# Dealing the passes over w_out unevenly over the sets of the value and gate stage

**Profiler page.** One profiled execution on the slowest core, in us unless ns is written; L12 is line 12 of the kernel. 1 busy time (PEld: TensorE's weight loads), 2 busy tenths in 40 slices (PEclk: granted clock), 3 DMA queues, 4 the chain that ended last, 5 costly groups with the idle time before them and its releaser, 6 DMA issues.

```text
span 3045.8 us, 38015 instructions; the slowest of 8 cores (3022.7 to 3045.8 us)
## 1 busy us (share of the span) xinstructions
PE 2688.7 (88%) x12049; PEld 1197.8 (39%) x12080; DVE 1917.0 (63%) x2015; ACT 1638.9 (54%) x1964; POOL 511.9 (17%) x364
## 2 busy tenths in 40 slices
PE   3545521899999999999999999999999999999998
PEld 1112210344444444444444444444444444444443
DVE  3688986778777787768777777776452332432421
ACT  2677874666767766678888888886010100100000
POOL 1222100323222223223222222220000000000000
PEclk8777755899999999999999999999999999999999
DMA  9999999788788877788899898987962342342430
GB/s 317 328 318 317 329 328 341 214 222 213 216 214 229 215 214 226 208 215 232 236 231 240 227 243 230 234 229 222 277 201 86 112 138 83 120 129 83 129 99 28
DMA packets 264965, 645.38 MB, mean 212 GB/s; under 512 B 17920, under 2 KB 165424, under 8 KB 239680
## 3 DMA queue, kind: packets, MB, share of 16 engines
q1 hardware_dynamic: 173232, 523.29, 59.8%
q10 hardware_dynamic: 88608, 101.21, 11.9%
q0 software_dynamic: 2928, 18.44, 1.6%
HBM read 540.63 MB, written 102.24 MB: 211 GB/s over the span
## 4 chain that ended last, share of the span: by engine, by line
PE 63%; DVE 11%; DMA 10%; issue 8%; ACT 6%; SPq 1%; ACTq 1%; DVEq 0%; POOL 0%; POOLq 0%
PE pvg L668 35%; PE pvg L732 25%; DMA ring<-wgvt 5%; DVE wop L1021 3%; ACT ring L1411 2%; PE pvg L761 2%; DMA ring<-xq 1%; DVE sg L1042 1%; DVE ub L1054 1%; DMA ringb<-wgvt 1%; ACT sn L1430 1%; DVE stk L841 1%; SPq L513 1%; ACT ring L1266 1%; DVE Mx L1069 1%
## 5 line engine op out<-in xcount | busy, mean ns | idle before, releaser
L668 PE MATMUL pvg<-q,wop 128*128 128x512 f16 x4096 | 948.7, 380 | 7.6 <-ACT sn L1430 4.1
L1587 POOL TENSOR_SCALAR ring<-ring,wsc 128x1024 f32<-128x1024 f32 x254 | 419.1, 1654 | 1251.1 <-DMA ring<-wgvt 1104.0
L668 PEld LDWEIGHTS pvg<-q,wop 128*128 128x128 fp8e4 x4096 | 400.4, 98 | 494.3 <-issue 16.4
L1430 ACT COPY sn<-pvg 128x512 f32<-128x512 f32 x512 | 294.5, 582 | 281.0 <-PE pvg L668 247.1
L732 PE MATMUL pvg<-qob,Tb 128*128 128x512 fp8e4 x1920 | 417.2, 379 | 1.7 <-DMA qob<-qo_sp 1.7
L1504 ACT ACTIVATE pvg<-Ta 128x2048 f32<-128x2048 f32 x15 | 28.2, 1882 | 696.8 <-DVE Ta L1194 696.8
L668 PE MATMUL pvg<-Ta,wop 128*128 128x512 f16 x1536 | 362.8, 379 | 10.8 <-ACT sn L1430 10.0
L668 PE MATMUL pvg<-Tb,wop 128*128 128x512 f16 x1536 | 364.1, 380 | 1.4 <-ACT sn L1430 1.4
L732 PEld LDWEIGHTS pvg<-qob,Tb 128*128 128x128 bf16 x1920 | 188.0, 98 | 228.8 <-issue 3.4
L1042 DVE TENSOR_TENSOR sg<-pvg,sn 128x1024 f32<-128x1024 f32 x128 | 156.7, 1224 | 175.2 <-PE pvg L668 118.0
L1194 DVE SCALAR_TENSOR_TENSOR Ta<-pvg,c2c,Ta 128x2048 f32<-128x2048 f32 x15 | 35.2, 2350 | 347.4 <-PE pvg L732 347.4
(11 more groups left out here) (189 smaller groups left out, 2891.4 us busy)
## 6 DMA issues: line engine op xcount, KB each, us to landing
ring<-woutT SPq DMA_DIRECT2D x256, 512.0 KB, 5.8
ring<-wgvt SPq DMA_DIRECT2D x252, 512.0 KB, 7.5
ringb<-wgvt SPq DMA_DIRECT2D x67, 1024.0 KB, 10.4
u_sp<-ub ACTq DMA_DIRECT2D x128, 512.0 KB, 6.4
ring<-u_sp SPq DMA_DIRECT2D x128, 512.0 KB, 7.6
ring<-wgvt SPq DMA_DIRECT2D x61, 1024.0 KB, 10.4
res<-xn ACTq DMA_DIRECT2D x16, 1024.0 KB, 13.2
qo_sp<-qo_t ACTq DMA_DIRECT2D x128, 128.0 KB, 7.6
```

Source lines behind the costliest of these rows:

```text
L668: r = e.matmul(o, w[:, k * 128:(k + 1) * 128], m[:, k * TS:(k + 1) * TS], start=(first and k == 0), stop=(k == 7), skip_group_check=not first)
L1430: e.copy(out=snap_of(i), in_=bank(1 - n % 2, b)).then_inc(s_sn, 1)
L1587: e.tensor_scalar(out=a, in0=a, scalar1=wsc[:, 1:2], scalar2=MAGIC, op0=ALU.mult, op1=ALU.add).then_inc(s_ts, 1)
```

**Old kernel.**

- median of 3 runs: 3047.08 us (3043.47 to 3047.51)
- profiled execution: 3047.34 us, span 3045.8 us (cores 3022.7 to 3045.8)
- TensorE busy: 2688.7 us, 88% of the span
- VectorE busy: 1917.0 us, 63%
- ScalarE busy: 1638.9 us, 54%
- mean DMA rate: 212 GB/s

**Task.**

```python
def _weight_quant(w):
    scale = 1.0 / jnp.maximum(jnp.mean(jnp.abs(w)), EPS)
    return jnp.clip(jnp.round(w * scale), -1.0, 1.0) / scale

def _bitlinear(x, w):
    return jnp.einsum('bsd,od->bso', _act_quant(x), _weight_quant(w))

x = layernorm(x + selective_scan_ffn(x, ...))          # 8 x 2048 x 2048
h = x * rsqrt(mean(x * x) + EPS) * w_norm
value, gate = split(_bitlinear(h, w_gv), 2)            # w_gv: 16384 x 2048
u = value * silu(gate)
out = layernorm(x + x + _bitlinear(u, w_out))          # w_out: 2048 x 8192; the residual is x
```

**Change tried.**

`out_jobs` says how many halves of w_out a set takes: six in each even set until all 128 are summed (sets 0 to 42, the last one two), then three in each even set from 44, and 3, 3 and 2 in the sets 124 to 126. The first third of a set's halves, rounded up, stands after the p7 copy and the others after the u2 copy. The loads are put in the same order, and the mean is taken in set 43, not 63.

```diff
+ABS_SETS = 44
+
+def out_jobs(n):
+    if n >= NSET - 4:
+        return (3, 3, 2, 0)[n - NSET + 4]
+    if n % 2:
+        return 0
+    if n == ABS_SETS - 2:
+        return 2 * HC - 6 * (ABS_SETS // 2 - 1)
+    return 6 if n < ABS_SETS else 3
...
-        for i in range(4):
-            if s in (0, 2) or jp == HC // 2 - 1:
-                if o < 4 * HC:
-                    seq.append(("out", o))
-                    o += 1
-            elif jp + 1 < HC // 2:
-                seq.append(("gv", jp + 1, GATE if s == 1 else VAL, i))
+        for i in range(out_jobs(n)):
+            seq.append(("out", o))
+            o += 1
+        if s in (1, 3) and jp + 1 < HC // 2:
+            seq += [("gv", jp + 1, GATE if s == 1 else VAL, i) for i in range(4)]
...
-                if n == 2 * HC // 2:
+                if n == ABS_SETS:
                     e.wait_ge(s_ord, 1)
...
-                if n == HC - 1:
+                if n == ABS_SETS - 1:
 
                     e.wait_ge(s_ored, 1)
...
-            if n == HC - 1:
+            if n == ABS_SETS - 1:
                 mean_out()
...
-        def job(n, i):
+        def jobs(n, part):
+
             jp, s = divmod(n, 4)
-            if s in (0, 2) or jp == HC // 2 - 1:
+            k = out_jobs(n)
+            first = (k + 2) // 3
+            for i in range(first) if part == 0 else range(first, k):
                 o = n_o[0]
                 if o < 2 * HC:
                     abs_out(o)
-                elif o < 4 * HC:
+                else:
                     tern_out(o - 2 * HC)
-                else:
-                    return
                 n_o[0] += 1
-            elif jp + 1 < HC // 2:
-                tern(jp + 1, GATE if s == 1 else VAL, i)
+            if s in (1, 3) and jp + 1 < HC // 2:
+                for i in (0,) if part == 0 else (1, 2, 3):
+                    tern(jp + 1, GATE if s == 1 else VAL, i)
...
-                job(n, 0)
+                jobs(n, 0)
                 through(n - 1, 1)
...
-                job(n, 0)
-            job(n, 1)
-            job(n, 2)
-            job(n, 3)
+                jobs(n, 0)
+            jobs(n, 1)
```

**Estimate beforehand.** The prediction took TensorE to bound the kernel where the change acts, idling in ternary sets for ScalarE's late PSUM copies: 3047 less 13 plus 1 to 2 gives 3035 us, range 3028 to 3046.

**Outcome.** Run time stayed within half a per cent, down by 0.28%.

The change makes the kernel faster by 0.28%: the ratio to the kernel before is 0.9972, with a 95% interval of 0.9962 to 0.9982. On the 3047.08 us of before that is about 3038.5 us; the undisturbed runs took 3032.4 to 3042.1 us, and runs that the chip's slower state disturbed are left out of this comparison. The profiled execution took 3042.13 us, with a span of 3040.6 us on its slowest core, core 4, which was also the slowest before.

The account below looks back on a forecast made before the run.

Parts of the forecast that it names:

- The gain: Ternary sets: two halves instead of three after the third copy, 2.4 us less, remove nearly all TensorE idle time, about 13 us.
- a delay of 1 us: End of the ternary stage: the last half moves one set later, which may delay the output product's first loads by 1 us.
- The hand-over of the mean: Between summing and making w_out ternary: the 2.5 us hand-over only moves earlier.
- The cost, the term that was mis-sized: Sum sets: loads rising from 216 to about 260 GB/s and the first set's two more halves cost 1 to 2 us.
- ScalarE holds: Sum sets: four sums after the third copy take about 5 us, less than 7.3 us for three ternary halves.
- The strongest way to the other side: Even sum sets: the sixth half, loaded once the first is freed, lands late; 22 sets lose 0.8 us each, 3052 us.

**Why the prediction was right, and which term was off.**

The main cause of the outcome: with three halves to a set ScalarE's copies of PSUM banks come in time and TensorE no longer waits in the sets that make w_out ternary (8.5 us of idle time a core before from 1400 to 2080 us, 0.1 us after); and more than half of what that and its neighbours win is paid back in the sets that only sum w_out, mostly because the half for a set's sixth sum can be asked for only when the first sum has freed one of the ring's five slots (TensorE's idle time there rose from 1.6 to 10.1 us a core). By the count of matmuls 17.5 us are won and 10.6 us lost; the spans fell by 7.0 us and the time by about 8.5 us, a ratio of 0.9972 (0.9962 to 0.9982). The forecast was 3035 us, 12 us faster, from 3028 to 3046; 3038.5 us is inside. That it came so near is partly luck: gain and cost were both put too low (13 against 17.5 us, 1 to 2 against 10.6 us), and the two errors cancel in part.

- **The gain.** The prediction held that a burst of three ternary halves after the third copy makes the fourth copy late, and that two halves there remove nearly all of the idle time, about 13 us. The mechanism held: no wait on ScalarE is left from 1400 to 2090 us on the slowest core, where there were 22 with 12.0 us in all. The size was a little low. On the slowest core 70 more matmuls fit in from 1400 to 2080 us, 15.1 us. Over all cores the count gives 11.6 us there and 5.9 us more around it, 3.1 of them in the last sets, where I had feared a delay of 1 us. The hand-over of the mean, taken as 2.5 us that only moves, fell to 1.6 us on the slowest core.
- **The cost, the term that was mis-sized.** The prediction said that four sums after the third copy take about 5 us, so "ScalarE holds", and allowed 1 to 2 us for the heavier loads and the first set. ScalarE's work does hold: with 132 sum passes but only four loads to a set TensorE waited 2.5 us a core. The loads don't come in time. The sixth half of a set can be asked for only after the first sum has freed a slot; in one set it was issued at 909.9 us and landed at 917.6, 7.7 us later, while the next four sums and ScalarE's other work covered 5.5 us; in a costlier one it took 12.1 us. The cost was 10.6 us by the count, not 1 to 2. Both parts of the term were too small together: TensorE's waits rose from 1.6 to 3.8 us a core in the first set and from nothing to 6.2 us in the later ones.
- **The strongest way to the other side** was this very one: the sixth half late in every even set, 0.8 us each, 3052 us. On the slowest core its total came true, 16.0 us in 15 waits, 3.1 of them in the first set. The half was late in every set there, by 1.3 to 6.7 us, but most of that ScalarE could hide from TensorE: four waits of 1.7 to 3.1 us came up to 705 us, and from 770 us on only six of 0.2 to 0.8 us, 3.0 us in all. It didn't turn the result, since the gain was larger than the 13 us set against it (on that core the counts give 18.7 us lost and 19.8 won) and the waits on the other cores were shorter (5.2 to 12.6 us). It had a sound mechanism and deserved a term in the sum.
- **Depth or rate.** The prediction put the danger of the loads as a rise from 216 to about 260 GB/s. With a sixth slot until the last sum, and everything else the same, the loads of the same core ran at 263 GB/s (253 with five slots), TensorE's waits fell from 10.0 to 4.4 us a core and the kernel reached a ratio of 0.994 (0.9925 to 0.9956). In the sets behind the first they fell from 6.2 to 0.4 us, so there it was the depth. In the first set, whose six loads start with the stage, they stayed (3.8 and 3.9 us); nothing was tried against those.
- **The two parts.** With the sums left at four to a set (40 of the 128 halves left out) the ternary dealing alone gave 0.9931 (0.9919 to 0.9944), the most seen here. With the sums at six and four ternary halves to a set the kernel stood at 0.9993 (0.9981 to 1.0005). I had expected 1.002 to 1.0035 there, since I took the ternary waits for as large as before; they were 7.0 and not 9.9 us a core, and why is open. The last sets, free of w_out there, also won 5.0 us by the count, where I had allowed up to 3.

TensorE's busy time understated what was at stake: from 1400 to 2080 us 8.4 us of idle time went, but 53.8 more matmuls fitted in, 11.6 us. The Trainium skill, "Perfetto Trace Analysis", Identifying the Most-Contended Engine, says that the busy share of matmuls is not a good measure of how close a kernel is to the roofline, because pipelined instructions look smaller in the trace. It doesn't speak of sizing a gain; this case's rows agree in so far as the count moved more (11.6 us) than the idle time did (8.4 us).

**What to carry to other kernels.**

When work is dealt in larger bursts, count the slots of the ring that feeds it as well as the engine's time: the item whose load must wait for the first item of the same burst is late as soon as the rest of the burst is shorter than issue to landing (here 5.5 against 7.7 us). What that costs is a second question: ScalarE stood idle 63.3 us on one core for such halves, and TensorE 16.0 us. An idle buffer can be that slot: the output buffer of the next phase took the loss away in all sets but the first. And count matmuls per stretch beside the busy time when a gain or a loss is to be sized.

**What the hardware showed beyond that.**

A load's time from issue to landing grew with the traffic. The table has the medians from 560 to 1000 us, averaged over the eight cores, of a 512 KB half of w_out, a 512 KB half of w_gv and the 512 KB store of the gated product:

| | GB/s a core | w_out | w_gv | store |
|---|---|---|---|---|
| before | 220 | 5.4 | 6.6 | 4.8 |
| the change | 257 | 6.3 | 8.7 | 7.0 |
| with the sixth slot (loads into the five old ones) | 262 | 7.6 | 9.0 | 8.4 |

The rate isn't all: with the sixth slot the cores lay between 260 and 264 GB/s, and their medians for w_out between 6.4 and 9.3 us; and six sums to a set with five slots, on the same occasion, gave 256 GB/s and 6.45 us. So the sixth slot didn't help by quicker loads. Each took longer to land, and was asked for early enough. What lengthens a landing stays open.

The fastest load of the ring in that stretch took 3.8 us on core 4 of the changed kernel. The Trainium skill, "SBUF — State Buffer", The DMA setup-cost knee, gives each transfer a fixed cost of about 2 us and 436 GB/s as its asymptote, which for 512 KB makes 2 + 1.2 = 3.2 us, an estimate from that page; the trace's fastest load is near it, and that core's medians, 6.7 us for w_out and 9.6 for w_gv, are two to three times as long.
